# Layer 0's normalised input made in transposed form by GpSimd and VectorE, with its row factors fetched through DRAM

## The edit

The host also sends each pair's `x` transposed, so a pair's load grows from 512 KB to 768 KB. The normalisation of layer 0 is no longer done by ScalarE and turned by TensorE. Its two factors per node (1/std and shift, 128 x 4 numbers) are written to DRAM, read back with every partition receiving all of them, and applied along the free dimension: GpSimd multiplies the transposed input, VectorE adds the shifts, ScalarE takes the relu while rounding, and VectorE takes it again in the rest. `norm0` and `turn_h0` go. All lists are put in another order, and some work moves over the border of a step.

```diff
-def build_program(nc, pairs, ..., b2_in, out):
+def build_program(nc, pairs, ..., b2_in, norm0_dram, out):
...
-        pair_in = sb("pair_in", [N, SLOTS, G * (D + 2 * N)])
+        pair_in = sb("pair_in", [N, SLOTS, G * (2 * D + 2 * N)])
+        xT_in = pair_in[:, :, G * (D + 2 * N):].rearrange("p u (g c n) -> p u g c n", g=G, c=KD)
...
+        norm0_cols = sb("norm0_cols", [N, 2, G])
+        norm0_rows = sb("norm0_rows", [N, N, 2, G])
+        h0T_pre = sb("h0T_pre", [N, G, KD, N])
+        h0T_raw = sb("h0T_raw", [N, G, KD, N])
...
         # SyncE
+            def norm0_rows_by_dram(s, k):
+                if s.on(k):
+                    sp.wait_ge(shift_done[0], s.n(k))
+                    sp.dma_start(norm0_dram[s.i - k], norm0_cols[:]).then_inc(norm0_written, 16)
+                    sp.wait_ge(norm0_written, 16 * s.n(k))
+                    if s.past(k + 1):
+                        sp.wait_ge(h0T_raw_done, s.n(k + 1))
+                    sp.dma_start(norm0_rows[:], norm0_dram[s.i - k].partition_broadcast(N))\
+                      .then_inc(norm0_rows_loaded, 16)
...
             def step(s):
-                (load of pair i + 4; load_late(0); store(3))
+                norm0_rows_by_dram(s, -3)
+                late_ahead(s, 0)
+                load_ahead(s, 0)
+                store(s, 3)
...
         # TensorE
-            def turn_h0(s, k):
-                if s.on(k):
-                    pe.wait_ge(normed_done[0], s.n(k))
-                    blocks(h0T_ps, of_pair(normed[0])).then_inc(h0T_ready, 1)
...
             def step(s):
-                (begins with qkv(2, 1), output(3, 1), y2(-1, 0); turn_h0(-2) between
-                 propagate2(1, 0) and propagate2(1, 1); ends with zb(2), y0(-1), turn_h2(1),
-                 output(2, 0), qkv(1, 0))
+                (begins with turn_r(1, 1), zb(3), y0(0), turn_h2(2), output(3), qkv(2),
+                 y2(-1, 0); ends with y1(-1, 1), turn_r(0, 0))
...
         # ScalarE
-            def norm0(s, k):
-                if s.on(k):
-                    if s.past(k + 1):
-                        act.wait_ge(h0T_ready, s.n(k + 1))
-                    norm(0, x_in[:, s.slot(k, SLOTS)], rstd[0], s.n(k))
...
             def h0T_part(s, k):
                 if s.on(k):
-                    act.wait_ge(h0T_ready, s.n(k))
+                    act.wait_ge(h0T_raw_done, s.n(k))
                     if s.past(k + 1):
                         act.wait_ge(y0_ready, s.n(k + 1))
-                    copy(joined(h0T_hi), h0T_ps).then_inc(h0T_hi_done, 1)
+                    copy(joined(h0T_hi), h0T_raw[:]..., ACT.Relu).then_inc(h0T_hi_done, 1)
...
         # VectorE
+            def h0T_shifted(s, k):
+                if s.on(k):
+                    row = norm0_rows[:, :, 1].rearrange("p n g -> p g n").unsqueeze(2).broadcast_to([N, G, KD, N])
+                    dve.wait_ge(h0T_pre_done, s.n(k))
+                    if s.past(k + 1):
+                        dve.wait_ge(h0T_hi_done, s.n(k + 1))
+                    dve.tensor_tensor(h0T_raw[:], h0T_pre[:], row, ALU.add).then_inc(h0T_raw_done, 1)
...
             def h0T_rest(s, k):
                 if s.on(k):
                     dve.wait_ge(h0T_hi_done, s.n(k))
-                    rest(joined(h0T_lo), h0T_ps, joined(h0T_hi)).then_inc(h0T_done, 1)
+                    dve.scalar_tensor_tensor(out=joined(h0T_lo), in0=h0T_raw[:]...,
+                                             scalar=0.0, in1=joined(h0T_hi).bitcast(F32),
+                                             op0=ALU.max, op1=ALU.subtract).then_inc(h0T_done, 1)
...
         # GpSimd
+            def h0T_scaled(s, k):
+                if s.on(k):
+                    row = norm0_rows[:, :, 0].rearrange("p n g -> p g n").unsqueeze(2).broadcast_to([N, G, KD, N])
+                    pool.wait_ge(norm0_rows_loaded, 16 * s.n(k))
+                    pool.wait_ge(pair_loaded[s.slot(k, SLOTS)], s.loads(k))
+                    if s.past(k + 1):
+                        pool.wait_ge(h0T_raw_done, s.n(k + 1))
+                    pool.tensor_tensor(h0T_pre[:], xT_in[:, s.slot(k, SLOTS)], row, ALU.mult)\
+                        .then_inc(h0T_pre_done, 1)
...
+    norm0_dram = nc.dram_tensor("norm0_dram", (graphs // 2, n, 2, 2), F32).ap()
```

More of the change, by code:

```diff
@@ L34, with build_program @@
 SLOTS = 4
-def build_program(nc, pairs, wk_in, wv0_in, cols_in, w1_in, w2_in, wqkv_in, w3_in, bk_in, b1_in, b2_in, out):
+def build_program(nc, pairs, wk_in, wv0_in, cols_in, w1_in, w2_in, wqkv_in, w3_in, bk_in, b1_in, b2_in, norm0_dram, out):
     G, N, D = 2, 128, 256
@@ L112, in build_program @@
         table_junk = sb("table_junk", [N, G])
-        shift = [sb(f"shift{n}", [N, G]) for n in range(4)]
-        rstd = [sb(f"rstd{n}", [N, G]) for n in range(4)]
-        normed = [sb(f"normed{n}", [N, G, D]) for n in range(4)]
+        norm0_cols = sb("norm0_cols", [N, 2, G])
+        norm0_rows = sb("norm0_rows", [N, N, 2, G])
+        shift = [norm0_cols[:, 1]] + [sb(f"shift{n}", [N, G])[:] for n in range(1, 4)]
+        rstd = [norm0_cols[:, 0]] + [sb(f"rstd{n}", [N, G])[:] for n in range(1, 4)]
+        normed = [None] + [sb(f"normed{n}", [N, G, D]) for n in range(1, 4)]
+        h0T_pre = sb("h0T_pre", [N, G, KD, N])
+        h0T_raw = sb("h0T_raw", [N, G, KD, N])
         held = sb("held", [N, 1])
@@ L225, in build_program @@
         moments_done, rstd_done, shift_done, normed_done = (
-            [sem(f"{name}_done{n}") for n in range(4)]
+            [None if (name, n) == ("normed", 0) else sem(f"{name}_done{n}") for n in range(4)]
             for name in ("moments", "rstd", "shift", "normed"))
+        norm0_written, norm0_rows_loaded, h0T_pre_done = sem("norm0_written"), sem("norm0_rows_loaded"), sem("h0T_pre_done")
         r_mean_done = [sem(f"r_mean_done{g}") for g in range(G)]
@@ L313, in load_late @@
             def load_late(slot, pair):
-                sp.dma_start(aT_late[:, slot], pairs[pair][:, G * (D + N):].rearrange("p (g n) -> p g n", g=G))\
+                sp.dma_start(aT_late[:, slot], pairs[pair][:, G * (D + N):G * (D + 2 * N)].rearrange("p (g n) -> p g n", g=G))\
                   .then_inc(late_loaded[slot], 16)
@@ L332, in _, with load_ahead, late_ahead, store @@
             load_pair(3, 3)
-            def step(s):
[L335 to L345, removed]
+            def load_ahead(s, k):
+                if s.on(k - SLOTS) and s.past(k):
+                    sp.wait_ge(x1_done, s.n(k))
+                    load_pair(s.slot(k, SLOTS), s.i - k + SLOTS)
+            def late_ahead(s, k):
+                if s.on(k):
+                    if s.past(k + SLOTS):
+                        sp.wait_ge(ak_ready, s.n(k + SLOTS))
+                        sp.wait_ge(aT_done, s.n(k + SLOTS))
+                    load_late(s.slot(k, SLOTS), s.i - k)
+            def norm0_rows_by_dram(s, k):
[7 more added lines that the diff above has]
+                      .then_inc(norm0_rows_loaded, 16)
+            def store(s, k):
+                if s.on(k):
+                    sp.wait_ge(x4_done, s.n(k))
+                    sp.dma_start(out[s.i - k], x4[:].rearrange("p g d -> p (g d)")).then_inc(stored, 16)
+            def step(s):
+                norm0_rows_by_dram(s, -3)
+                late_ahead(s, 0)
+                load_ahead(s, 0)
+                store(s, 3)
             steps(step, step, step)
@@ L583, in fill, with step @@
             def fill(s):
+                turn_r(s, 1, 1)
+                prepare_u(s)
+                keep_busy(s, -3, 0, 18)
+                zb(s, 3, 0)
+                zb(s, 3, 1)
+                y0(s, 0, 0)
+                turn_h2(s, 2)
+                y0(s, 0, 1)
+                keep_busy(s, 0, 3, 6)
+                output(s, 3, 0)
+                qkv(s, 2, 0)
+                qkv(s, 2, 1)
                 output(s, 3, 1)
-                qkv(s, 2, 1)
                 keep_busy(s, -1, 0, 8)
-                keep_busy(s, -3, 0, 18)
+                mean_k(s, 2, 0)
+                mean_k(s, 2, 1)
                 y2(s, -1, 0)
                 y2(s, -1, 1)
-                keep_busy(s, 0, 3, 6)
+                weight_rows(s, 2)
+                conv2(s, 1, 0)
+                score_rows(s, -1)
+                prepare_beta(s)
+                propagate(s, 0, 0)
+                propagate(s, 0, 1)
+                conv2(s, 1, 1)
+                gram(s, -1)
+                conv1(s, 0, 0)
+                propagate2(s, 1, 0)
+                propagate2(s, 1, 1)
+                keep_busy(s, -2, 0, 16)
+                turn_t(s, -1)
+                conv1(s, 0, 1)
+                y1(s, -1, 0)
+                turn_h3(s, 2)
+                y1(s, -1, 1)
+                prepare_w2_mean(s)
+                turn_r(s, 0, 0)
+            def step(s):
+                turn_r(s, 1, 1)
+                zb(s, 3, 0)
+                zb(s, 3, 1)
+                y0(s, 0, 0)
+                y0(s, 0, 1)
+                turn_h2(s, 2)
```

(221 more changed lines are left out.)

41 lines of the change are left out of this document (9 added, 32 removed).

## What the kernel has to compute

```python
def _layernorm(x, axis=-1, eps=1e-05):
    m = jnp.mean(x, axis=axis, keepdims=True)
    v = jnp.var(x, axis=axis, keepdims=True)
    return (x - m) / jnp.sqrt(v + eps)

h = jnp.maximum(_layernorm(x, axis=-1), 0.0)                  # x: 128 x 128 x 256
# layer 0
Xw = X @ Wv + bv
sj, si = Xw @ aw[:d, 0], Xw @ aw[d:, 0]
e = leaky_relu(sj[:, None, :] + si[:, :, None] + ab[0], negative_slope=0.2)
alpha_matrix = A * jnp.exp(e)
transition = alpha_matrix / (jnp.sum(alpha_matrix, axis=-1, keepdims=True) + 1e-12)
for k in range(3):
    H = H + Xk @ Wk[k] + bk[k]
    Xk = transition @ Xk
x = x + relu(H)
# layers 1 to 3 follow in the same form: norm, relu, layer, sum
```

## Where the time went without the edit

| | |
|---|---|
| time of the profiled execution, its span | 1506.23 us, 1504.4 us |
| granted TensorE clock, mean of the span | 0.994 |
| TensorE (PE) busy | 1475.4 us, 98% |
| VectorE (DVE) busy | 1225.3 us, 81% |
| ScalarE (ACT) busy | 1075.8 us, 72% |
| GpSimd (POOL) busy | 798.7 us, 53% |
| chain that ended last | PE 95%, DVE 2% |
| from 100 to 1400 us, 1300 us | PE 1300.00, DVE 1097.04, ACT 966.70, POOL 721.03 us busy |
| from 0 to 60 us | PE 50.62 us busy |
| the last DMA issue of the start (a pair's load) | 9.21 us |
| first `h0T_lo` (VectorE, start and duration) | 14.82 and 0.69 us |

### One profiled run, no edit

How to read it: one execution, slowest core, us unless ns; L and a number is a source line. 1 busy time by engine, 2 the same in 40 slices (tenths; PEclk the granted TensorE clock), 3 DMA queues, 4 the chain that set the end, 5 groups by cost and what they waited for, 6 DMA issues and landing times.

```text
span 1504.4 us, 33837 instructions
## 1 busy us (share of the span) xinstructions
PE 1475.4 (98%) x11188; PEld 1420.0 (94%) x11188; DVE 1225.3 (81%) x4243; ACT 1075.8 (72%) x2697; POOL 798.7 (53%) x1740
## 2 busy tenths in 40 slices
PE   8999999999999999999999999999999999999986
PEld 7899999999999999999999999999999999999976
DVE  5788888888888888888888888888888888888862
ACT  4667777777777777777777777777777777777752
POOL 2555555555555555555555555555555555555441
PEclk9999999999999999999999999999999999999997
DMA  4101101101101111111110110110110110110000
GB/s 176 36 25 50 50 26 50 50 26 50 51 28 48 50 35 42 51 40 36 50 43 33 50 43 33 51 43 33 51 44 33 50 43 33 50 43 23 22 15 15
DMA packets 29807, 64.71 MB, mean 43 GB/s; under 512 B 3393, under 2 KB 11969, under 8 KB 29633
## 3 DMA queue, kind: packets, MB, share of 16 engines
q1 hardware_dynamic: 29632, 62.54, 12.3%
HBM read 45.75 MB, written 16.78 MB: 42 GB/s over the span
## 4 chain that ended last, share of the span: by engine, by line
PE 95%; DVE 2%; issue 1%; ACT 1%; POOL 0%; POOLq 0%; ACTq 0%
PE psum L357 24%; PE psum L359 24%; PE psum L358 24%; PE psum L402 9%; PE psum L485 4%; PE psum L520 4%; PE psum L423 2%; PE psum L544 2%; PE psum L554 1%; PE psum L431 1%; PE psum L456 1%; PE psum L368 1%; ACT normed L736 0%; DVE x L1276 0%; DVE stats L1060 0%
## 5 line engine op out<-in xcount | busy, mean ns | idle before, releaser
L1425 POOL TENSOR_TENSOR var_eps<-moments,eps_ln 128x2 f32<-128x2 f32 x256 | 51.5, 201 | 365.6 <-DVE moments L1068 365.6
L357 PE MATMUL psum<-wk_hi,h0T_hi 128*128 128x256 f32 (+1 forms) x768 | 232.4, 303 | 5.2 <-DVE h0T_lo L970 3.4
L359 PE MATMUL psum<-wk_hi,h0T_lo 128*128 128x256 f32 (+1 forms) x768 | 216.2, 282 | 0.0
L358 PE MATMUL psum<-wk_lo,h0T_hi 128*128 128x256 f32 (+1 forms) x768 | 215.8, 281 | 0.0
L1435 POOL TENSOR_TENSOR rstd<-var_eps,minus_half 128x2 f32<-128x2 f32 x256 | 177.7, 694 | 0.0
L357 PE MATMUL psum<-w_hi,h3T_hi 128*128 128x256 f32 x512 | 151.5, 296 | 6.6 <-DVE zb_lo L973 3.7
L1482 POOL TENSOR_TENSOR trans<-alpha,row_inv 128x256 f32<-128x256 f32 x64 | 39.4, 615 | 216.9 <-DVE row_inv L1165 216.9
L357 PEld LDWEIGHTS psum<-wk_hi,h0T_hi 128*128 128x128 f32 x768 | 145.0, 189 | 9.8 <-DVE h0T_lo L970 3.8
L357 PE MATMUL psum<-w_hi,rT_hi 128*128 128x256 f32 x512 | 153.2, 299 | 0.0
L358 PEld LDWEIGHTS psum<-wk_lo,h0T_hi 128*128 128x128 f32 x768 | 145.6, 190 | 2.7
L358 PE MATMUL psum<-w_lo,h3T_hi 128*128 128x256 f32 x512 | 146.0, 285 | 0.0
(11 more groups left out here) (158 smaller groups left out, 5342.1 us busy)
## 6 DMA issues: line engine op xcount, KB each, us to landing
pair_in<-in_pairs SPq DMA_DIRECT2D x63, 512.0 KB, 3.6
out_x<-x SPq DMA_DIRECT2D x64, 256.0 KB, 2.0
aT_late<-in_pairs SPq DMA_DIRECT2D x64, 128.0 KB, 3.5
x<-in_w SPq DMA_DIRECT2D x2, 512.0 KB, 9.3
pair_in<-in_pairs SPq DMA_DIRECT2D x2, 256.0 KB, 4.2
wk_f<-in_wk SPq DMA_DIRECT2D x1, 512.0 KB, 5.9
w_f<-in_w SPq DMA_DIRECT2D x1, 512.0 KB, 8.2
bk_f<-in_bk SPq DMA_DIRECT2D x1, 384.0 KB, 6.3
```

Source lines behind the costliest of these rows:

```text
L357: pe.matmul(dst, lh, rh, start=first, stop=False)
L358: pe.matmul(dst, lh, rl, start=False, stop=False)
L359: last = pe.matmul(dst, ll, rh, start=False, stop=n == len(terms) - 1)
L1425: pool.tensor_tensor(var_eps[layer][:], moments[layer][:, :, 1], eps_ln[:], ALU.add)\
```

## On the chip

The kernel now needs 3.8% more time.

The changed kernel takes 1561.54 us (median of four runs, 1559.13 to 1563.33) against 1505.28 us for the kernel before: the ratio is 1.0376, with a 95% interval of 1.0355 to 1.0397. The profiled execution has a span of 1560.0 us against 1504.4 us, so 55.6 us are to be explained.

A forecast was written before the change was run, and what follows sets the result against it. The prediction took TensorE to bound the kernel: 1506 us, less 28 for removed transposes, plus 4 for late VectorE results and 11 for the later start, gives 1493 us, range 1476 to 1509 us (8 times in 10).

The forecast's parts named there:

- TensorE bounds the kernel: Whole kernel: TensorE busy for all 1300 us between 100 and 1400 us, 95% of the chain of waits.
- the 28 us: Layer 0's four transposes leaving TensorE's list: 0.43 us per pair, 28 us gained over 64 pairs.
- VectorE's fuller list: Steady steps: added 0.69 us add makes a few VectorE results late for TensorE, 0.05 to 0.1 us per step, 4 us.
- other side: Steady steps: new order with fuller VectorE, or SyncE held up, costs 0.6 us each, 38 us, 1527 us; slower: chance 0.12.
- the sum: Whole kernel: 1506 us, less 28 for transposes, plus 4 for VectorE and 11 for the start, gives 1493 us.
- The start is 11 us late: Start: factors' trip through DRAM behind the loads makes TensorE's first layer 0 operand ready near 26.5 us, 11 us late.
- the round trip has a step of slack: Steady steps: the factors' write to DRAM and read back has one step to spare; no cost in the forecast.

## Looking back

### Why the prediction was wrong

The main cause of the 56 us is a longer steady step, in which TensorE waits for three results of VectorE, about 1.0 us in all. The larger share of the 56 us comes with the new order of the lists, not with the new path. The order alone, with layer 0's input made as before by ScalarE and TensorE's transposes, took 1543.0 us against 1503.1 us for the kernel before in the same comparison: 40 us. The new path on top of it takes the time to 1561.5 us, about 18 us more, where it was forecast to gain. Both parts are shown by runs; that the old order with the new path would be faster than the kernel before is not, since that was not tried. In time, 32 of the 56 us lie in the 56 steady steps, 17 before the first pair's sum, 5 in the seven steps behind it and 1 at the end.

**TensorE bounds the kernel, and what leaves its list is time as long as the others keep up.** Right for the kernel before, where TensorE never waited; the condition is what failed. Of the 0.44 us of transposes taken away, 0.28 us per step were kept: the stretch in which they stood fell from 4.20 to 3.91 us. The rest became a wait, since TensorE now reaches `y1` before `tT_lo` is there (16.4 us of waiting in 48 steps). That wait was absent with the transposes put back and stayed when VectorE's add was taken away. `tT_lo` was ready 8.2 us after the score rows in all three runs, so neither the add nor GpSimd's new product makes it late: the removed transposes uncovered it. The new order has its share, since `tT_lo` began 0.6 us after ScalarE had made `tT_hi`, behind other work in VectorE's list, against 0.03 us in the kernel before. At 0.28 us in 56 to 64 steps the 28 us were 16 to 18 us.

**VectorE's fuller list costs 0.05 to 0.1 us per step, 4 us in all.** This is the step that failed. What the term was for, results of VectorE that reach TensorE late, cost about 1.0 us per step and not 0.05 to 0.1: 0.44 us in the stretch with the score rows, 0.16 us at `y1` and 0.38 us at `y0`. It was sized from the share of busy time (84% going to 89%), and a share doesn't tell whether the added work stands ahead of a result that is about to be waited for. The add did: it stood between `h3T_rest` and `y1_rest`, `y1_lo` began 1.06 us after its input was ready, and TensorE lost 0.38 us in each step there. Without the add the kernel took 1538.6 us, 23 us less. With the add merely moved behind `y1_rest` it took 1547.7 us, 14 us less; the remainder came back as a wait for `zb_lo`, so part of the cost is place and part is plain work. The add was mis-sized as well: 1.13 us, not the 0.69 us of a like sum, because its row of factors is read with 16 bytes between elements: with the factors laid side by side it took 0.68 us.

**The order of the lists.** The forecast named it only in its other side and gave it nothing in the sum, which is the larger part of the miss. It could have been read in TensorE's two lists: `score_rows` now follows `weight_rows` with nothing between, where the twelve matmuls of a `conv2` (1.4 us) had stood and given VectorE time to make `s_sb`. The trace of the changed kernel shows TensorE waiting 0.31 us there in every step. The stretch from `y2` to `conv1` took 6.68 us before, 7.11 after and 7.10 with the old path in the new order, so all 0.43 us are the order's, 0.31 of them this wait (the rest is spread over small distances, and no run assigns it); with the score rows put two calls later it was 6.95 us and the time 1553.1 us. The order also lengthened the start: with the old path in the new order the first pair reached its sum 4.7 us later than before, and the next seven steps took 7.9 us more, of which 3.0 are the steady loss and the rest fits a lower granted clock in that stretch.

**The start is 11 us late.** The mechanism was right, the size too small. The first layer 0 operand was ready at 30.4 us, 14.9 us later than before, where 26.5 us had been forecast. The factors' write landed at 22.9 us and not at 20: the forecast went by a load issued at 8.3 us, but two more stood behind it, and the last landed at 21.3 us already in the kernel before. Product, add, rounding and rest took 4.3 us and not 3.3. The first pair's sum came 17.0 us later; 4.7 us of these are the order's and 12.3 the path's.

The forecast had no term for TensorE's clock. While TensorE waited 11 us for the operand, the granted clock fell to 1.2 GHz, until 35.9 us, and fell again from 53.0 to 59.8 us; by the distances between matmuls this cost at most 4.7 us, 1.8 of them before the first pair's sum.

With the first pair's trip issued by ScalarE on its own queue the write was issued 3.9 us earlier and landed after 6.7 us instead of 13.0, and the kernel took 1552.3 us, 9 us less, of which about 7 lie in the start. The read of the factors, issued at 12.7 us, landed before three loads that SyncE had issued up to 3.9 us earlier. The Trainium skill, "DMA: Bandwidth & Descriptors", section "Queues, rings and completion order", says that each DMA engine takes turns between the queues that have work for it, packet by packet; that the read passed those loads agrees with it.

**In the steady state the round trip has a step of slack.** Right, as far as the steady steps go. SyncE stood 203 us in all behind the wait for the last add, but GpSimd waited only 0.5 us for a store between 100 and 1400 us, and VectorE for no load after the first. How thin this is showed when the write was made in 4-byte elements and took 8.0 us: loads and stores came late and the kernel took 1951 us.

**The sum.** Per step, in us: order +0.44, transposes and the wait that they uncovered -0.28, the add +0.38, the rest +0.02, together +0.56; 56 steps make 31 of the 32.4 us measured. This closes by stretches of TensorE's list; it is not a sum of separate runs. The start adds 17.0, the first seven steps 4.9, the end 1.2. The forecast's other side, a wait of 0.6 us per step and 1527 us, named the right mechanism, with 0.6 of the 1.0 us that TensorE lost per step.

### What to carry to other kernels

When the engine that bounds a kernel is relieved, look in the timeline at each result that it takes next and at how long before use it was ready: the relief is worth no more than the smallest such slack, here 0.28 of 0.44 us. Price work added to an in-order engine by what stands right behind it in its list and who waits for that, not by the engine's busy share. And treat a change that also reorders the lists as two changes: the new order with the old path took one run and accounted for 40 of the 56 us.

### What the runs showed of the hardware

A row operand read with 16 bytes between its float32 elements makes VectorE's 128x512 sum 1.13 us instead of 0.68, and GpSimd's product 1.56 instead of 1.32; the only difference between the two runs in these instructions is that distance. The Trainium skill, "SBUF — State Buffer", section "Door 1: The DMA port swizzle", says that SBUF is read in lines of 16 bytes and each step to a new line costs extra, and both instructions agree. The "GPSIMD Engine Reference" of the Trainium skill, section "Performance pitfalls for Q7 kernels", gives a read with a step over 8 bytes 50% more; here, with one of two inputs spaced so, it was 18%, and the measurement decides for this instruction.

GpSimd's small instructions grow where VectorE reads two inputs from SBUF. The timeline of the changed kernel, GpSimd beside the VectorE rows at 702.83 and 703.85 us above:

```profile
702.90 1.44 POOL L1464 TENSOR_TENSOR mean_neg<-moments,minus_one 128x2 f32<-128x2 f32 x1
704.30 0.69 POOL L1469 TENSOR_TENSOR rstd<-var_eps,minus_half 128x2 f32<-128x2 f32 x1
```

An instruction of 0.20 us took 1.44 and ended at 704.34 us, just behind the `aT_lo` that ended at 704.29, through the add and the rest after it. In the kernel before its mean was 197 ns, here 445, and without the add 247. The Trainium skill, "SBUF — State Buffer", section "SBUF: two separate sides", calls this an exclusive lock on a port pair that the two engines share, held for a whole instruction, also by a VectorE operation with two SBUF inputs; the trace agrees. It cost TensorE nothing that these traces show.

A DMA that writes the same 2 KB to DRAM in elements of 4 bytes instead of pieces of 16 took 8.0 us instead of 1.4 us, from its issue to the issue that waits for it.

While TensorE waited 11 us for an operand its granted clock went from 2.4 to 1.2 GHz, and it stayed there for 5.4 us after the operand had come: matmuls of 256 columns then started 0.21 us apart instead of 0.12.
